# ViT tower with two attention layers: value preparation placed inside the per-unit attention loop, on a 32-column image layout

**Trace summary.** One profiled execution on the slowest core, in us unless ns is written; L12 is line 12 of the kernel. 1 busy time (PEld: TensorE's weight loads), 2 busy tenths in 40 slices (PEclk: granted clock), 3 DMA queues, 4 the chain that ended last, 5 costly groups with the idle time before them and its releaser, 6 DMA issues. The chain is left out here.

```text
span 960.4 us, 17805 instructions
## 1 busy us (share of the span) xinstructions
PE 752.9 (78%) x6209; PEld 638.8 (67%) x6210; DVE 539.2 (56%) x1016; ACT 436.7 (45%) x831; POOL 427.5 (45%) x363
## 2 busy tenths in 40 slices
PE   5999999999996029988888797675977862999930
PEld 5888888888885028887887755463555742999930
DVE  4899999999995044655555535454564540222224
ACT  1777777777778024444544311212412202555510
POOL 4677777777775077777777300011000334000034
PEclk9999999999999568999999955676966855999975
DMA  8744468646872775555555330000000472111112
GB/s 223 203 130 133 131 182 232 187 134 181 231 252 92 201 211 147 156 154 148 159 151 148 106 113 1 2 1 1 1 2 22 183 221 63 49 50 48 52 47 70
DMA packets 81574, 115.65 MB, mean 120 GB/s; under 512 B 11221, under 2 KB 61370, under 8 KB 81146
## 3 DMA queue, kind: packets, MB, share of 16 engines
q1 hardware_dynamic: 70138, 81.83, 29.8%
q0 software_dynamic: 11392, 33.24, 12.2%
HBM read 91.74 MB, written 23.30 MB: 120 GB/s over the span
## 5 line engine op out<-in xcount | busy, mean ns | idle before, releaser
L553 PE MATMUL psum<-power,tT 128*128 128x192 f32 x864 | 157.7, 338 | 70.4 <-DVE tT L669 70.4
L553 PEld LDWEIGHTS psum<-power,tT 128*128 128x128 f32 x864 | 144.2, 195 | 81.3 <-issue 41.4
L288 PE MATMUL ps<-dft,fold 112*112 112x97 f32 x1536 | 169.7, 265 | 18.9 <-POOL fold L255 10.5
L288 PEld LDWEIGHTS ps<-dft,fold 112*112 112x112 f32 x1536 | 164.1, 179 | 27.5 <-DVE folded L360 15.4
L498 POOL DMA_INDIRECT rows<-power_table,rank_row x144 | 146.6, 1018 | 70.9 <-issue 42.7
L262 POOL TENSOR_TENSOR ss<-uv 97x388 f32<-97x388 f32 x96 | 119.5, 1266 | 77.9 <-ACT uv L328 77.9
L601 ACT ACTIVATE scaled<-rows,swaps 128x384 f32<-128x384 f32 x144 | 80.7, 607 | 125.9 <-DMA rows<-power_table,rank_row 118.0
L669 DVE SCALAR_TENSOR_TENSOR tT<-rows,swaps,scaled 128x384 f32<-128x384 f32 x144 | 82.5, 615 | 84.1 <-ACT scaled L601 82.2
L360 DVE TENSOR_TENSOR folded<-ps,far 112x388 f32<-112x388 f32 x192 | 98.5, 554 | 17.7 <-ACT far L316 17.7
L255 POOL TENSOR_TENSOR fold<-img 112x896 f32<-112x896 f32 x48 | 102.0, 2125 | 12.1 <-DMA img<-in_x 7.0
L377 DVE TENSOR_TENSOR uv<-ps,odd 97x388 f32<-97x388 f32 x192 | 98.6, 555 | 14.2 <-ACT odd L321 12.7
(11 more groups left out here) (155 smaller groups left out, 952.7 us busy)
## 6 DMA issues: line engine op xcount, KB each, us to landing
img<-in_x SPq DMA_DIRECT2D x48, 784.0 KB, 5.2
power_table<-power SPq DMA_DIRECT2D x16, 576.0 KB
power<-in_w_tok SPq DMA_DIRECT2D x3, 1728.0 KB, 10.2
power_table<-power SPq DMA_DIRECT2D x1, 4656.0 KB
power<-in_w SPq DMA_DIRECT2D x8, 579.0 KB, 8.2
power<-in_w SPq DMA_DIRECT2D x4, 1152.0 KB, 11.0
rows<-power_table,rank_row POOLq DMA_INDIRECT x144, 3.1
expert_inputs<-zeros SPq DMA_DIRECT2D x1, 2304.0 KB, 11.1
```

The lines of the kernel that those rows point to most:

```text
L288: last = pe.matmul(ps1[0:HALF, j % 2, i, col:col + FREQ], fold[:, j // UPG % FOLD_RING, part, x0:x0 + HALF], dft[:, part * FREQ:(part + 1) ...
L553: last = pe.matmul(ps[:, q % 2, 0:DIM], points[:, j % SWAPPED, c, s].rearrange("p h b -> p (h b)"), wt[:, c, s, chunk, :], start=(chunk == ...
```

**Starting point.**

| what | value |
|---|---|
| time, median of 3 (lowest to highest) | 965.65 us (965.31 to 968.04) |
| profiled execution: its time, its span | 962.21 us, 960.4 us |
| mean granted TensorE clock | 0.863 |
| busy share: PE, PEld, DVE, ACT, POOL | 78%, 67%, 56%, 45%, 45% |
| layer 0: first value matmuls to first transposes of the second loop | 552.4 to 592.8 us |
| layer 0: to the first output projection of the chain | 637.6 us |
| layer 1: first transposes of the input | 654.0 us |
| layer 1: first transposes of the second loop | 709.8 us |
| layer 1: first output projection of the chain | 748.3 us |

**Reference program.**

```python
# 64 images, s = 17 tokens, 12 heads of 16
qkv = (x @ W_attn + b_attn).reshape(b, s, 3, H, HS)
scores = jnp.einsum('bqhd,bkhd->bhqk', q, k) / scale      # layer 0: causal mask
attn = jax.nn.softmax(scores, axis=-1)
out = jnp.einsum('bhqk,bkhd->bqhd', attn, v).reshape(b, s, H * HS)
h = layernorm(x + out @ W_proj + b_proj)
# layer 1: the same with layernorm(x) ahead of it, no mask, then the router and 8 experts, top 2
```

**Modification.** Value projection, spreading and masking become part of the loop over units, one unit ahead of its scores. `xT` holds each image on 32 columns (17 tokens, 15 zeros), so that one 128-column matmul projects four images. `own_values` does both groups of a lane in one 384-column matmul. ScalarE copies the spread values out of PSUM, and GpSimd multiplies them by `own_v` in place. All parts of the loop have one PSUM bank instead of two, since eight banks now serve all of them at once. In layer 1 all three chunks of transposes and query and key projections come before the loop, and VectorE places all keys, in one instruction for each half and chunk. The output projection has four banks and starts a step earlier. The fills of `xT`, `q` and `x_all` move from before the ring stage into it, and two of the four patch buffers of that stage lie elsewhere.

```diff
-    X_BANK, QK_BANK, V_BANK, OWN_BANK = 0, 1, 3, 4
-    SCORE_BANK, TURN_BANK, VALUE_BANK, BACK_BANK = 0, 2, 4, 6
+    SCORE_BANK, TURN_BANK, VALUE_BANK, V_BANK, BACK_BANK, OWN_BANK = 0, 1, 2, 3, 3, 4
+    X_BANK, QK_BANK, OUT_BANK = 4, (6, 7, 1, 2), 4
...
+    def images_of(c):
+        first, last = [min(BATCH, n * TC // SEQ) for n in (c, c + 1)]
+        return first, BATCH if c == NC - 1 else last
+    def lane_parts(c):
+        at, end = c * TC, min((c + 1) * TC, TOKENS)
+        parts = []
+        while at < end:
+            whole = (end - at) // SEQ if at % SEQ == 0 else 0
+            n = whole * SEQ if whole else min(SEQ - at % SEQ, end - at)
+            parts.append((at - c * TC, at // SEQ, max(whole, 1), at % SEQ, SEQ if whole else n))
+            at += n
+        return parts
...
-        for t in range(G + max(lag for lag, _ in parts)):
+        for t in range(G + 4):
             for lag, f in parts:
                 if lag <= t < G + lag:
                     f(t - lag)
-            if tile_part and t >= G + 2:
-                while tiles < TT and (t == G + 3 or output_units(tiles) <= t - 4):
+            if tile_part and t >= G + 1:
+                while tiles < TT and (t == G + 3 or (output_units(tiles) <= t - 4 and (t > G + 1 or tiles < 4))):
                     tile_part(tiles)
                     tiles += 1
...
-        pool.wait_ge(W["half_set"], 1)
+        pool.wait_ge(W["fills_set"], 2)
+        for u in range(G):
+            pool.wait_ge(own_out, u + 1)
+            own = v_own[u // (G // 2)][:, u % (G // 2)].rearrange("p r g e -> p (r g) e")
+            pool.tensor_tensor(own, own, W["own_v"][:, None, :].to_broadcast([HS, 2 * LANES, DIM]), ALU.mult
+                               ).then_inc(v_done, 1)
...
         def project_v(u):
             if L1:
-                pe.wait_ge(xT_done, 2 * min(NC, -(-((u + 1) * UT + LANE) // TC)))
+                pe.wait_ge(xT_done, 2 * min(NC, -(-(u + 1) * UT // TC)))
             at_least(pe, v_out, u)
+            at_least(pe, oT_done, u - 4)
             for g in range(2):
                 for h in range(2):
                     rows = KH if L1 else KH + h
-                    for r in range(LANES):
-                        first = image(u, g, r) * SEQ
-                        last = pe.matmul(psum[r * LANE:(r + 1) * LANE, V_BANK, g * DIM:(g + 1) * DIM],
-                                         xT[0:rows, h, first:first + LANE], W["wv"][0:rows, h, :],
-                                         start=(h == 0), stop=(h == 1))
+                    first = image(u, g, 0) * LANE
+                    last = pe.matmul(psum[:, V_BANK, g * DIM:(g + 1) * DIM], xT[0:rows, h, first:first + P],
+                                     W["wv"][0:rows, h, :], start=(h == 0), stop=(h == 1))
             last.then_inc(v_mm, 1)
         def own_values(u):
             pe.wait_ge(v_out, u + 1)
-            at_least(pe, v_done, u)
-            for g in range(2):
-                for r in range(LANES):
-                    lane = slice(r * LANE, r * LANE + SEQ)
-                    last = pe.matmul(psum[0:HS, OWN_BANK + r, g * DIM:(g + 1) * DIM], W["spread"][lane, :],
-                                     v[lane, u % 2, g * DIM:(g + 1) * DIM], start=True, stop=True)
+            at_least(pe, own_out, u)
+            for r in range(LANES):
+                lane = slice(r * LANE, r * LANE + SEQ)
+                last = pe.matmul(psum[0:HS, OWN_BANK + r, 0:2 * DIM], W["spread"][lane, :], v[lane, u % 2, :],
+                                 start=True, stop=True)
             last.then_inc(own_mm, 1)
...
         def scores(u):
-            at_least(pe, less, u - 1)
+            if u == 0:
+                qk_complete(pe)
+            at_least(pe, less, u)
             for g in range(2):
                 for h in range(2):
                     for r in range(LANES):
                         first = image(u, g, r) * SEQ
-                        last = pe.matmul(psum[r * LANE:(r + 1) * LANE, SCORE_BANK + u % 2, (g * 2 + h) * HS:(g * 2 + h + 1) * HS],
+                        last = pe.matmul(psum[r * LANE:(r + 1) * LANE, SCORE_BANK, (g * 2 + h) * HS:(g * 2 + h + 1) * HS],
                                          q[:, h, first:first + LANE], k_own[:, h, :, first:first + SEQ],
                                          start=True, stop=True)
...
         def p_transposes(u):
             pe.wait_ge(exped, u + 1)
-            at_least(pe, pT_done, u - 1)
+            at_least(pe, pT_done, u)
...
         def values(u):
-            if u == 0:
-                pe.wait_ge(v_done, G)
+            pe.wait_ge(v_done, u + 1)
             pe.wait_ge(pT_done, u + 1)
-            at_least(pe, o_done, u - 1)
+            at_least(pe, o_done, u)
             for g in range(2):
...
         def o_transposes(u):
             pe.wait_ge(o_done, u + 1)
-            at_least(pe, oT_done, u - 1)
+            pe.wait_ge(v_out, min(G, u + 5))
+            at_least(pe, oT_done, u)
...
-            at_least(pe, z_done, t - 1)
+            at_least(pe, z_done, t - 3)
...
-        by_units([(2, p_transposes), (3, values), (4, o_transposes), (0, scores)], out_projection)
         if L1:
+            x_transposes(0)
+            x_transposes(1)
+            projections(0)
+            x_transposes(2)
+            projections(1)
+            projections(2)
+        else:
+            pe.wait_ge(W["pads_set"], 2)
+            qk_complete(pe)
+        by_units([(1, scores), (0, project_v), (1, own_values), (2, p_transposes), (3, values), (4, o_transposes)],
+                 out_projection)
+        if L1:
+            pe.wait_ge(less, G)
...
+                for at, img, count, pos, n in lane_parts(c):
+                    last = act.activation(lanes[:, h, img:img + count, pos:pos + n],
+                                          psum[0:KH, X_BANK + h, at:at + count * n].rearrange("p (b s) -> p b s", s=n),
+                                          ACT.Identity, scale=W["g1"][:, h:h + 1], bias=W["b1"][:, h:h + 1])
+                last.then_inc(xT_done, 1)
+        def copy_q(c):
+            first, last_img = images_of(c)
             for t in range(2):
                 act.wait_ge(qk_mm, c * 4 + t + 1)
-                act.activation(q[:, t, c * TC:(c + 1) * TC], psum[0:KH, QK_BANK + t, 0:TC], ACT.Copy).then_inc(qk_act, 1)
-            act.wait_ge(qk_mm, c * 4 + 3)
-            own_n = min(TC, TOKENS - c * TC)
-            for n in range(HPH):
-                last = act.activation(k_own[:, 0, n, c * TC:c * TC + own_n], psum[0:KH, QK_BANK, 0:own_n], ACT.Identity,
-                                      scale=W["own"][:, n:n + 1])
-            last.then_inc(qk_act, 1)
+                act.activation(q[:, t, first * SEQ:last_img * SEQ], psum[0:KH, QK_BANK[t], 0:(last_img - first) * SEQ], ACT.Copy
+                               ).then_inc(q_act, 1)
...
+        def copy_own(u):
+            act.wait_ge(own_mm, u + 1)
+            for r in range(0, LANES, 2):
+                last = act.activation(v_own[u // (G // 2)][:, u % (G // 2), r:r + 2].rearrange("p r g e -> p r (g e)"),
+                                      psum[0:HS, OWN_BANK + r:OWN_BANK + r + 2, 0:2 * DIM], ACT.Copy)
+            last.then_inc(own_out, 1)
...
-        by_units([(0, exponent), (2, copy_pT), (4, copy_oT)])
+        if L1:
+            copy_xT(0)
+            copy_xT(1)
+            copy_q(0)
+            copy_xT(2)
+            copy_q(1)
+            copy_q(2)
+        by_units([(0, copy_v), (1, exponent), (1, copy_own), (2, copy_pT), (4, copy_oT)])
...
         def place_k(c):
-            dve.wait_ge(qk_mm, c * 4 + 4)
-            own_n = min(TC, TOKENS - c * TC)
-            for n in range(HPH):
-                last = dve.tensor_scalar(k_own[:, 1, n, c * TC:c * TC + own_n], psum[0:KH, QK_BANK + 1, 0:own_n],
-                                         W["own"][:, n:n + 1], None, ALU.mult)
-            last.then_inc(k_dve, 1)
-        def place_v(u):
-            dve.wait_ge(own_mm, u + 1)
-            for r in range(0, LANES, 2):
-                last = dve.tensor_tensor(v_own[u // (G // 2)][:, u % (G // 2), r:r + 2],
-                                         psum[0:HS, OWN_BANK + r:OWN_BANK + r + 2, 0:2 * DIM].rearrange(
-                                             "p r (g e) -> p r g e", g=2),
-                                         W["own_v"][:, None, None, :].to_broadcast([HS, 2, 2, DIM]), ALU.mult)
-            last.then_inc(v_done, 1)
+            first, last_img = images_of(c)
+            n = (last_img - first) * SEQ
+            for h in range(2):
+                dve.wait_ge(qk_mm, c * 4 + 3 + h)
+                dve.tensor_tensor(k_own[:, h, :, first * SEQ:last_img * SEQ],
+                                  psum[0:KH, QK_BANK[2 + h], None, 0:n].to_broadcast([KH, HPH, n]),
+                                  W["own"][:, :, None].to_broadcast([KH, HPH, n]), ALU.mult).then_inc(k_dve, 1)
...
```

(104 more changed lines are left out.)

67 lines of the change are left out of this document (16 added, 51 removed).

**Estimate beforehand.** The prediction took TensorE, mostly at half clock, to bound the kernel where the change acts. Its terms were 965.6 - 17 (layer 0) - 7 (layer 1) - 1 (output banks, moved fills) = 941 us, range 925 to 959.

**After the run.** Run time went down by 5.9%.

| | before | changed |
|---|---|---|
| median | 966.06 us (10 runs) | 917.44 us (10 runs, 905.38 to 926.00) |
| ratio, by the faster group of runs | 1 | 0.9406, 95% interval 0.9377 to 0.9436 |
| profiled execution: time, span | 962.21, 960.4 us | 907.54, 905.7 us |
| mean granted clock | 0.863 | 0.896 |
| PE busy | 752.9 us | 724.2 us |

By the ratio the change takes away about 57 us (5.9% of 966 us) and leaves about 909 us; by the two medians it takes away 48.6 us.

The account below looks back on a forecast made before the run.

Parts of the forecast that it names:

- What it saves is the idle third of the second loop, which the value work now fills.: Layer 0's second loop: PE busy 14 of 20 us, waiting for softmax engines; value work fills the idle time, 11 us saved.
- The forecast for layer 0: Layer 0 up to the output projection: 85 us becomes about 74 us at half clock; 17 us saved with some full clock.
- The step of the loop: Layer 0's new loop: 4.3 us value work plus 4.3 us rest, 8.6 us at half clock; about 5.7 us at full.
- I expect the fuller matmuls to earn the full clock.: Layer 0's loop: fuller matmuls bring full clock for part of it, so 17 us are saved.
- That the projection is not shortened by width: Value projection: four lanes already ran side by side, so four full matmuls stream about as long.
- Layer 1: 7 us: Layer 1: output projection reached at 741 us, between 733 at full and 755 at half clock, against 748.3; 7 us saved.
- The key placement: Layer 1, before the loop: all keys on VectorE, some 14 us in a row, delay the first scores to about 681 us.
- Four output banks and moved fills: 1 us: Output projection with four banks, and the fills moved away: 1 us saved.
- Strongest way to no gain: Both layers at half clock, single banks and GpSimd masking add 1.5 us a step, layer 1 loses 19 us; near 980 us.

**Why the prediction was wrong.**

The prediction was 941 us, range 925 to 959 us; about 909 us came out (917.44 us as the median of all ten runs). The sign was right, but partly by luck: the forecast put 24 of its 25 us down to the values in the loop, which are worth 16 us, and nothing to the edit that is worth most.

The main cause is an order of work on ScalarE and VectorE. The lags in the new loop put the softmax parts one step later, so that ScalarE copies a unit's turned probabilities, and VectorE divides by its sums, one exponent and one mask sooner. That edit alone, put into the kernel before with nothing else, took it from 966.0 to 927.35 us (ratio 0.9601, 0.9573 to 0.9630), 38.65 of the 57 us. About half of that is idle time of TensorE that is gone (19.7 us in the loops of the two layers), the other half the higher clock at which the same matmuls then ran (18.6 us); why the clock rose was not tested. Undoing the copy of the probabilities and the division in the changed kernel gave 970.29 us, with single PSUM banks having a part in it that was not measured by itself. Filling the loop with the values is worth about 16 us more: with the values ahead of the loop and everything else of the change the kernel took 924.75 us. With 32-column instead of 128-column projections in both kernels it is worth 23 us (925.81 against 902.73 us).

- **"What it saves is the idle third of the second loop, which the value work now fills."** This is the step that failed: it took the idle time as given, to be filled, and put the changed lags at nothing without a reason. The idle time was read rightly (PE busy 14 of 20 us) and put down to "the softmax engines" as if it were their work. It wasn't: VectorE was busy 9 and ScalarE 4 of those 20 us. All of them stood in one ring of waits (scores, mask, exponent, copy, value product, next scores), which the trace shows closed by the order of two instructions on ScalarE: a copy whose transposes had run at 601.25 us ran at 609.91 us, behind the exponent of a later unit. The changed lags stood in the diff and weren't followed engine by engine. With the ring open and no value work in it, the two loops fell from 49.1 and 42.2 us to 27.4 and 25.6 us. The forecast for layer 0 was 11 us at half clock and 17 us with the full clock for part of the loop; 28.6 us were measured up to the output projection.
- **The step of the loop.** The forecast was 8.6 us at half clock and 5.7 us at full clock, held by ScalarE. At full clock it is 5.12 us, all PE, in layer 1, and 5.8 to 5.9 us in layer 0, where ScalarE does hold PE for 0.6 to 0.8 us a step. At half clock no complete step is in the trace; the parts of one add up to 9.4 us (2.86 projection, 1.55 spreading, 1.03 turning, 1.44 value product, 1.02 turning back, 1.52 scores), somewhat above the forecast.
- **"I expect the fuller matmuls to earn the full clock."** The clock came, but not from them. With 32-column matmuls in the same loop the clock of layer 0 was 0.85 against 0.75, and the kernel took 902.73 us; with 128-column matmuls in a stage of their own it was 0.52. All loops in the old order have 0.56 to 0.66 and all in the new one 0.70 to 1.00, but freedom from waits alone doesn't explain it: the changed kernel's layer 0 ran some 25 us at half clock with PE never idle. The cause stays open.
- **That the projection is not shortened by width.** Right: 2.72 us narrow, 2.86 us wide at half clock, 1.51 and 1.50 us at full clock. The kernel with narrow projections was even about 7 us shorter than the changed one. The Trainium skill, "TensorEngine Tiling (Array Packing)", Performance Considerations, recommends column tiling where the stationary operand has few columns; the trace agrees in so far as four lanes of 32 columns take no more time than one matmul of 128.
- **Layer 1: 7 us.** 34 us were measured: from the first transposes of layer 1 to its output projection 94.3 us passed before and 60.3 us after. Two terms were too large. The key placement was sized well (14 us forecast, 14.2 us in the trace), but the first scores came 21.7 us after the layer's start, not 27 us, since placement of one chunk runs beside projection of the next. And the loop took 38.6 us, not the 52 us given for full clock. The order alone shortened this stretch from 94.3 to 77.7 us, 16.6 of the 34 us.
- **Four output banks and moved fills: 1 us.** Not found. The stretch from layer 0's output projection to layer 1's first transposes took 19.4 us against 16.4 us, and the ring stage ended 4.1 us later in the profiled execution; which edit does it was not tested.
- **"Strongest way to no gain": single banks and GpSimd masking cost 1.5 us a step, clock at half, near 980 us.** (Its own terms add up to 984 us: 965.6 plus 19, less 1.) It didn't happen in the changed kernel. With two instructions of ScalarE and VectorE put back in the old order something near it did, 970.29 us at a clock of 0.56 and 0.59. GpSimd's masking had no effect on the whole: with VectorE masking again the kernel took 905.72 us, the same within the intervals.

The parts of the change other than overlap and order (layout, copies by ScalarE, masking by GpSimd, layer 1's new sequence, single banks) nearly cancel out: order alone gave 927.35 us, order and these parts 924.75 us. What each of them is worth on its own was not measured. Their stages differ, though: layer 1 up to the output projection takes 69.3 us with them and 77.7 us without, layer 0 68.6 and 64.2 us.

**What to carry to other kernels.**

Where a software pipeline leaves every engine partly idle, write down for each engine which unit's work stands ahead of which, and follow one product's wait around the ring; an instruction that is ready but stands behind one that isn't can cost as much as work. Moving three instructions of each unit ahead by one unit took 39 us out of 966 here, with no work removed; half of it came as a higher clock, which should not be counted on elsewhere. Look at a changed lag in a diff as a change of its own, on each engine, before giving its gain to the parts with longer names. Before planning to fill an engine's idle time, find out what it waits for. If the waits form a ring, filling leaves the ring in place; with the ring closed, the kernel with the filling took 970 us against 966 us without it (and with paired banks), and with the ring open the filling was worth 16 us.

**What the runs showed of the hardware that was not expected.**

**A dense stretch does not by itself bring the full clock.** In layer 0's value stage PE was busy 34.2 of 36.9 us at a mean clock of 0.52, with 128-column matmuls (values in a stage of their own), and in the kernel before 35.98 of 40.33 us at 0.52 with 32-column ones. In layer 1 of the kernel before the clock was back at 1.00 some 8 us after the first query and key projection (657.3 us) and stayed there up to 700 us, through the same value work. The Trainium skill, "TensorE: Matmul & The Clock Gate", What's actually happening, says that activity releases the throttle. Layer 1 agrees, and layer 0's value stage doesn't: in the kernel before PE was busy 5.00 of 5.00 us in each of four windows in a row (560 to 580 us), all at 0.50. What made the difference was not tested and stays open.

**A two-input VectorE instruction waits for GpSimd.** The subtraction of the row maximum reads two SBUF operands in layer 0, and PSUM and SBUF in layer 1. The changed kernel's trace, by tile forms (instructions, shortest/median/longest ns), and the timeline of one such instruction:

```profile
L1118 DVE TENSOR_TENSOR power<-power,mx x8: 583/2346/3454, 561.6 to 604.5; 128x408 f32<-128x408 f32 x8
L1118 DVE TENSOR_TENSOR power<-psum,mx x8: 582/583/583, 655.8 to 687.7; 128x408 f32<-128x408 f32 x8
```

```profile
591.23 3.44 POOL L864 TENSOR_TENSOR v_own<-v_own,c_own_v 102x1536 f32<-102x1536 f32 x1 [2.49 <-ACT v_own L1054]
...
592.84 2.27 DVE L1118 TENSOR_TENSOR power<-power,mx 128x408 f32<-128x408 f32 x1
```

With both operands in SBUF the median is 2346 ns against 583 ns from PSUM. The instruction at 592.84 us ended at 595.11 us, 0.44 us after GpSimd's product (591.23 us and 3.44 us). All six subtractions of layer 0 that started inside such a product ended 0.44 to 0.45 us after it, while the two that started outside one took 0.58 us. The Trainium skill, "SBUF — State Buffer", SBUF: two separate sides, says that the two engines share a pair of ports under an exclusive lock and that "the other fully blocks"; the trace agrees. A reduction with one SBUF operand was not held: in layer 1 one took its 0.57 us at 659.50 us, inside GpSimd's product of 659.23 us and 3.45 us. With the masking on VectorE all eight subtractions of layer 0 took 0.58 us; layer 0 was no shorter (56.6 us), at a lower clock (0.70 against 0.75) and with the masking now on VectorE.
